# A state-space mixer's projections and scan merged into one block, with decays between the projections, W_out transposed during the norm and small parameters loaded during attention

## What was changed

The two blocks become one, with one set of PSUM tiles. W_out is loaded first and transposed before and between the first projections; its rows' memory is used again for the decays from the start (`eA`) and for `xdt`. B and C are projected and convolved first, z last. The repeats of dA, the differences, bounds and exponentials are put between the projections, by quarters of the heads. GpSimd multiplies both halves of `eA` by C, where VectorE and GpSimd took one half each. The Silu of z is taken at the end, over four tiles at a time. The last two row tiles of W_in are transposed between later projections. The seven loads of small parameters move to the queue just ahead of the last group of attention heads, and the loads of the first expert's weights follow the mask's.

```diff
+            load_mixer_parameters(sp, io, keep)
...
+def load_mixer_parameters(sp, io, keep):
+    column = lambda name: io[name].rearrange("(c p) -> p c", p=P)
+    sp.dma_start(keep.dtb[:], io["L0_attn_dt_bias"].partition_broadcast(P)).then_inc(keep.mix_par_in, 16)
+    sp.dma_start(keep.al[:], io["L0_attn_A_log"].partition_broadcast(P)).then_inc(keep.mix_par_in, 16)
+    sp.dma_start(keep.cw[:], io["L0_attn_conv_w"].rearrange("(c p) k -> p c k", p=P)).then_inc(keep.mix_par_in, 16)
+    sp.dma_start(keep.cb[:], column("L0_attn_conv_b"), allow_slow_non_contiguous=True).then_inc(keep.mix_par_in, 16)
+    sp.dma_start(keep.nw[:], column("L0_attn_norm_weight"), allow_slow_non_contiguous=True).then_inc(keep.mix_par_in, 16)
+    for k in range(P // HP):
+        src = io["L0_attn_D"].rearrange("(c k) -> k c", k=P // HP)[k].partition_broadcast(HP)
+        sp.dma_start(keep.dsk[k * HP:(k + 1) * HP, :], src, allow_slow_non_contiguous=True).then_inc(keep.mix_par_in, 16)
...
+def mixer(nc, io, keep):
...
+        old = keep.wo[:].rearrange("p m n -> p (m n)")
+        eA = old[:, 0:NH * P].rearrange("p (h l) -> p h l", h=NH)
+        xdt = old[:, NH * P:NH * P + NCH * DI].rearrange("p (c n) -> p c n", c=NCH)
+        xdd = un[:].rearrange("p t n -> p (t n)")
+        st = w[:].rearrange("p t n -> p (t n)")
+        ysq, yg = (keep.dAU[:, c].rearrange("p h l -> p (h l)").rearrange("p (k l) -> p k l", k=CT) for c in range(NCH))
...
+        ps_x = [p.ps(f"ps_xz{i}", [P, DM]) for i in range(3)]
+        ps_r = [p.ps(f"ps_rep{i}", [P, DM]) for i in range(3)]
+        ps_a = [p.ps(f"ps_ma{i}", [P, DM]) for i in range(2)]
...
+        ORDER = [BT, CTT] + list(range(CT)) + list(range(XT, XT + CT))
+        PAIRS = [CT // 2] + list(range(CT // 2))
...
         def _(sp):
+            sp.dma_start(keep.wo[:], io["L0_attn_W_out"].rearrange("(c p) n -> p c n", p=P)).then_inc(keep.w_out_in, 16)
             sp.dma_start(wdt[:], wv[(CT + XT) * P:, :]).then_inc(s["wd_in"], 16)
             for j in range(2):
                 sp.dma_start(w[:, j, :], mixer_rows(io, TURNED + j)).then_inc(w_in[j], 16)
-            sp.dma_start(cw[:], io["L0_attn_conv_w"].rearrange("(c p) k -> p c k", p=P)).then_inc(s["conv_in"], 16)
-            sp.dma_start(cb[:], io["L0_attn_conv_b"].rearrange("(c p) -> p c", p=P), allow_slow_non_contiguous=True).then_inc(s["conv_in"], 16)
-            sp.dma_start(dtb[:], io["L0_attn_dt_bias"].partition_broadcast(P)).then_inc(keep.mix_par_in, 16)
-            sp.dma_start(al[:], io["L0_attn_A_log"].partition_broadcast(P)).then_inc(keep.mix_par_in, 16)
-            sp.dma_start(keep.nw[:], io["L0_attn_norm_weight"].rearrange("(c p) -> p c", p=P), allow_slow_non_contiguous=True).then_inc(keep.mix_par_in, 16)
-            for k in range(P // HP):
-                src = io["L0_attn_D"].rearrange("(c k) -> k c", k=P // HP)[k].partition_broadcast(HP)
-                sp.dma_start(keep.dsk[k * HP:(k + 1) * HP, :], src, allow_slow_non_contiguous=True).then_inc(keep.mix_par_in, 16)
-            sp.dma_start(keep.wo[:], io["L0_attn_W_out"].rearrange("(c p) n -> p c n", p=P)).then_inc(keep.w_out_in, 16)
             for c in range(MC):
                 sp.dma_start(keep.mu[:, c], io["L0_ffn_mask_up_w"][:, c * P:(c + 1) * P, :].rearrange("g p i -> p g i")).then_inc(keep.mu_in, 16)
+            load_expert(sp, io, keep, 0, 0)
...
             for c in range(NCH):
                 pool.tensor_tensor(keep.dAU[:, c], bc(keep.dA[:, c, :], 2, P), bc(keep.tri[:], 1, NH), ALU.mult).then_inc(keep.dAU_ready, 1)
+            pool.wait_ge(s["xc_pairs"], 1)
+            for i in range(2):
+                pool.wait_ge(s["eA_ready"], 2 * i + 2)
+                part = slice(i * NH // 2, (i + 1) * NH // 2)
+                pool.tensor_tensor(eA[:, part], eA[:, part], bc(keep.xc[:, cols(CTT, 1)], 1, NH // 2), ALU.mult).then_inc(s["eA_scaled"], 1)
...
+            out_weights(0)
...
+            for k in range(1, 5):
+                out_weights(k)
...
+            read(0)
+            act.activation(t1[:], t1[:], ACT.Ln, bias=1.0).then_inc(s["l1"], 1)
+            read(1)
+            out_weights(5)
+            read(2)
+            out_weights(6)
+            read(3)
+            out_weights(7)
+            gate(0)
+            read(4)
+            read(5)
+            gate(1)
+            read(6)
+            read(7)
+            gate(2)
+            read(8)
+            read(9)
+            read(10)
+            rows_high(0)
+            decay(0)
+            act.wait_ge(s["dst_sub"], 1)
+            act.activation(dst[:], dst[:], ACT.Exp).then_inc(s["dst_ready"], 1)
+            read(11)
+            from_start(0)
+            read(12)
+            from_start(1)
+            rows_high(1)
+            read(13)
+            from_start(2)
+            read(14)
+            from_start(3)
+            decay(1)
+            read(15)
+            gate(3)
+            read(16)
+            gate(4)
+            read(17)
+            act.wait_ge(s["xz_read"], XT + CT)
+            for i in range(2):
+                part = slice(i * CT // 2 * LQ, (i + 1) * CT // 2 * LQ)
+                act.activation(keep.zs[:, part], keep.zs[:, part], ACT.Silu).then_inc(s["zs_ready"], 1)
+                act.wait_ge(s["st_ps"], 1)
+                act.activation(st[:, i * DM:(i + 1) * DM], ps_x[i][:], ACT.Copy).then_inc(s["st_ready"], 1)
...
+            conv(1)
+            conv(2)
+            dve.wait_ge(s["acs_ps"], 1)
+            dve.wait_ge(s["gt_ps"], NCH)
+            dve.wait_ge(s["bt_ps"], 1)
+            link(dve.tensor_copy(acs[:], ps_a[0][:, 4 * P - NCH * NH:].rearrange("p (c h) -> p c h", c=NCH)))
             for c in range(NCH):
-                act.wait_ge(s["seg_sub"], c + 1)
-                act.activation(seg[:, c], seg[:, c], ACT.Exp).then_inc(s["seg_exp"], 1)
-                if c == 0:
-                    act.wait_ge(s["dst_sub"], 1)
-                    act.activation(dst[:], dst[:], ACT.Exp).then_inc(s["dst_ready"], 1)
-                else:
-                    act.activation(eA[:], ps_r[:], ACT.Exp).then_inc(s["eA_ready"], 1)
-            act.wait_ge(s["st_ps"], 1)
-            for i in range(2):
-                act.activation(st[:, i * DM:(i + 1) * DM], ps_a[i][:], ACT.Copy).then_inc(s["st_ready"], 1)
-            act.wait_ge(s["zero_in"], 1)
-            act.wait_ge(keep.mix_par_in, 80)
+                dve.tensor_tensor(gt[:, c, :], ps_a[0][:, c * P:(c + 1) * P], keep.tri[:], ALU.mult).then_inc(s["gt_ready"], 1)
+            dve.tensor_copy(bt[:], ps_a[0][:, 2 * P:3 * P]).then_inc(s["bt_ready"], 1)
+            differences(0, 0)
+            differences(0, 1)
+            conv(3)
+            differences(0, 2)
+            differences(0, 3)
+            dve.wait_ge(s["rep_read"], 4)
+            at_most_zero(0)
+            dve.tensor_scalar(dst[:], dst[:], 0.0, None, ALU.add).then_inc(s["dst_sub"], 1)
+            conv(4)
+            rows_low(0)
+            for q in range(4):
+                differences(1, q)
+            at_most_zero(1)
+            rows_low(1)
+            weights(0)
+            inputs(0, 0)
+            inputs(0, 1)
+            dve.wait_ge(s["dst_ready"], 1)
+            dve.wait_ge(s["xdt_ready"], 2)
+            dve.tensor_tensor(xdd.rearrange("p (h e) -> p h e", e=HP), xdt[:, 0, :].rearrange("p (h e) -> p h e", e=HP),
+                              bc(dst[:], 2, HP), ALU.mult).then_inc(s["xdd_ready"], 1)
+            weights(1)
+            inputs(1, 0)
+            inputs(1, 1)
...
+            pe.wait_ge(keep.w_out_in, 16)
+            for k in range(3):
+                turn_out(k)
+            pe.wait_ge(s["wd_in"], 16)
+            for c in range(MC):
+                last = pe.transpose(ps_a[0][:, c * NH:(c + 1) * NH], wdt[:, c * P:(c + 1) * P], keep.ident[0:NH, 0:NH])
+            last.then_inc(s["wdT_ps"], 1)
+            pe.wait_ge(s["un_ready"], QT)
+            for c in range(MC):
+                for t in range(QT):
+                    last = pe.transpose(ps_x[c // 2][:, (c % 2) * LQ + t * P:(c % 2) * LQ + (t + 1) * P],
+                                        un[:, t, c * P:(c + 1) * P], keep.ident[:])
+                if c % 2:
+                    last.then_inc(s["uT_ps"], 1)
+            turn_out(3)
+            pe.wait_ge(s["ul_ready"], 2)
+            pe.wait_ge(s["wdl_ready"], 1)
+            for t in range(QT):
+                every = passes(uh, ul, wdh, wdl)
+                at = MC * NH + t * NH
+                for n, (a, b, c) in enumerate(every):
+                    last = pe.matmul(ps_a[0][:, at:at + NH], a[:, c, t * P:(t + 1) * P], b[:, c, :], start=n == 0, stop=n == len(every) - 1)
+            last.then_inc(s["dt_ps"], 1)
+            part(0)
+            turn_out(4)
+            part(1)
+            turn_out(5)
+            part(2)
+            turn_out(6)
+            part(3)
+            turn_out(7)
+            part(4)
+            part(5)
+            part(6)
+            cumulate()
```

(204 more changed lines are left out.)

207 lines of the change are left out of this document (47 added, 160 removed).

## The computation

```python
zxbcdt = jnp.einsum('bld,ed->ble', u, W_in)          # u = layernorm(x)
z, xBC, dt = zxbcdt[..., :DI], zxbcdt[..., DI:DI + D_XBC], zxbcdt[..., DI + D_XBC:]
xBC = silu(causal_conv1d(xBC, conv_w, conv_b))       # 4 taps
x, B, C = split(xBC)                                 # 1024, 128, 128
dt = softplus(dt + dt_bias)
dA = dt * -exp(A_log)
A_cs = jnp.cumsum(dA, axis=-1)                       # inside each chunk
Lmat = where(tril, exp(A_cs[..., :, None] - A_cs[..., None, :]), 0)
Y_diag = einsum('bclhn,bcshn,bhcls,bcshp->bclhp', C, B, Lmat, x * dt)
states = einsum('bclhn,bhcl,bclhp->bchpn', B, exp(A_cs[..., -1:] - A_cs), x * dt)
Y_off = einsum('bclhn,bchpn,bhcl->bclhp', C, prev_states, exp(A_cs))
y = Y_diag + Y_off + x * D
yg = y * silu(z)
y = yg * rsqrt(mean(yg * yg) + EPS) * norm_weight
x = residual + jnp.einsum('bld,ed->ble', y, W_out)
```

## Baseline

| what | value |
|---|---|
| time, median of 3 runs (lowest to highest) | 859.36 us (858.1 to 861.05) |
| profiled execution: time, span | 864.42 us, 862.7 us |
| mean granted TensorE clock | 0.895 |
| busy share: PE, DVE, ACT, POOL | 82%, 60%, 43%, 34% |
| norm of the mixer begins; first projection begins | 579.31 us, 587.57 us |
| loop over head pairs begins; router begins | 653.77 us, 682.75 us |

### One profiled run, no edit

One profiled execution on the slowest core, in us unless ns is written; L12 is line 12 of the kernel. 1 busy time (PEld: TensorE's weight loads), 2 busy tenths in 40 slices (PEclk: granted clock), 3 DMA queues, 4 the chain that ended last, 5 costly groups with the idle time before them and its releaser, 6 DMA issues. The chain is left out here.

```text
span 862.7 us, 13619 instructions
## 1 busy us (share of the span) xinstructions
PE 705.7 (82%) x5139; PEld 531.9 (62%) x5139; DVE 521.4 (60%) x922; ACT 373.5 (43%) x693; POOL 293.5 (34%) x240
## 2 busy tenths in 40 slices
PE   2856958999798996989978599859769677999997
PEld 2445836776466764667744366429735457899996
DVE  3773575676557775577755467034873344777674
ACT  1340443466454665546655356403333143434441
POOL 2010752768456685467854235500300100000000
PEclk9955966999799998999999789978988777999999
DMA  9712025222272212722218552014020202333410
GB/s 308 251 37 84 20 53 142 60 62 49 71 202 60 60 38 63 221 60 51 48 31 248 169 145 66 2 35 106 4 100 2 80 29 81 121 101 103 167 34 25
DMA packets 48207, 77.49 MB, mean 90 GB/s; under 512 B 15934, under 2 KB 28238, under 8 KB 47918
## 3 DMA queue, kind: packets, MB, share of 16 engines
q1 hardware_dynamic: 46238, 73.88, 30.3%
q10 hardware_dynamic: 1904, 2.74, 1.0%
HBM read 39.80 MB, written 5.24 MB: 52 GB/s over the span
## 5 line engine op out<-in xcount | busy, mean ns | idle before, releaser
L745 POOL TENSOR_TENSOR probs_pair_sum<-probs 128x512 f32<-128x512 f32 x128 | 166.7, 1320 | 187.7 <-PE ps_o L1052 171.0
L880 DVE TENSOR_REDUCE row_max<-ps_m 128x1 f32<-128x512 f32 (+1 forms) x256 | 169.5, 683 | 89.1 <-PE ps_m L1013 87.6
L801 ACT ACTIVATE probs<-ps_e 128x512 f32<-128x512 f32 x256 | 149.2, 599 | 148.5 <-PE ps_e L1029 146.3
L1013 PE MATMUL ps_m<-k_stack,q_group 96*128 96x512 f32 (+1 forms) x256 | 116.6, 468 | 15.2 <-DVE row_max L880 10.4
L1029 PE MATMUL ps_e<-q_group,k_stack 99*128 99x256 f32 x512 | 114.3, 308 | 14.8 <-DVE q_group L894 11.1
L1029 PEld LDWEIGHTS ps_e<-q_group,k_stack 99*128 99x128 f32 x512 | 92.4, 198 | 44.0 <-issue 13.5
L725 POOL TENSOR_TENSOR k_rstd<-k_var,minus_half 128x16 f32<-128x16 f32 x32 | 94.4, 2950 | 2.6 <-POOL k_var L722 0.2
L1042 PE MATMUL ps_o<-probs,v 128*32 128x256 f32 x1024 | 81.6, 411 | 0.0
L1013 PEld LDWEIGHTS ps_m<-k_stack,q_group 96*128 96x128 f32 x256 | 50.5, 202 | 47.7 <-DVE row_max L880 21.8
L1052 PE MATMUL ps_o<-probs_pair_sum,ones_hd 128*32 128x256 f32 x512 | 52.6, 399 | 3.1 <-POOL probs_pair_sum L745 3.1
L1042 PEld LDWEIGHTS ps_o<-probs,v 128*32 128x32 f32 x1024 | 31.8, 116 | 26.4 <-issue 8.2
(11 more groups left out here) (374 smaller groups left out, 1389.8 us busy)
## 6 DMA issues: line engine op xcount, KB each, us to landing
k_stack<-k_T_hi SPq DMA_DIRECT2D x128, 128.0 KB, 2.5
k_stack<-k_T_lo SPq DMA_DIRECT2D x64, 128.0 KB, 2.9
v<-v_new SPq DMA_DIRECT2D x12, 512.0 KB, 3.3
down_rows<-L_ffn_down_proj_w SPq DMA_DIRECT2D x8, 704.0 KB, 7.3
ctx_in<-ctx SPq DMA_DIRECT2D x8, 512.0 KB, 12.2
x<-L_attn_W_in SPq DMA_DIRECT2D x16, 256.0 KB, 3.0
gate_rows<-L_ffn_gate_proj_w SPq DMA_DIRECT2D x8, 512.0 KB, 4.0
up_rows<-L_ffn_up_proj_w SPq DMA_DIRECT2D x8, 512.0 KB, 5.2
```

The lines of the kernel that those rows point to most:

```text
L745: pool.tensor_tensor(prs[:, pair % 2, :], probs(n * UN + 2 * j), probs(n * UN + 2 * j + 1), ALU.add).then_inc(s["pair_ready"], 1)
L801: act.activation(probs(i), ps_e[u % 2][:], ACT.Exp).then_inc(s["p_ready"], 1)
L880: dve.reduce_max(mx[:, t, kb:kb + 1], ps_m[u % 2][:, 0:keys_in(kb)], AX.X).then_inc(s["mx_ready"], 1)
L1013: pe.matmul(ps_m[u % 2][:, 0:m], qg[0:3 * HD, h, t * P:(t + 1) * P], kst[h % 2][0:3 * HD, kb * BK:kb * BK + m], start=True, stop=True).the ...
```

## A guess before measuring

No one engine was taken to bound the mixer, two chains one behind the other, with VectorE setting the pace after dA. 859.4 - 6 (earlier loop) + 2 (parameter loads) gave 855 us, range 845 to 866.

## On the chip

Slower: a run takes 1.5% more time than it did.

The changed kernel takes 873.40 us (median of 4 runs, 871.84 to 874.13), the kernel before 859.45 us: a ratio of 1.0148, 95% interval 1.0118 to 1.0178. It is 14 us slower. The profiled execution took 874.13 us, its span is 872.4 us, and the mean granted clock is 0.891.

A forecast was written before the change was run, and what follows sets the result against it.

The forecast's parts named there:

- 6 us gained in the mixer: Mixer up to the loop over head pairs: the loop starts at 647 to 648 us instead of 653.8, a gain of 6.
- 2 us lost by the small parameter loads in attention: Attention's DMA queue: issue of the parameter loads and d_skip's 10.9 us hold up key stores; 2 us allowed.
- the worst case, attention without slack: Attention: 11 us of landing and 5 of issue stretch it whole, +16, about 869 us; slower overall had chance 0.20.
- the first projection 9 us later and dA 2 us later: Mixer's front: TensorE waits for W_out, then transposes and dt's products; first tile about 9 us later, dA about 2.
- the early dA: Mixer's front: with B and C first, dA is ready only about 2 us later than in the kernel before.
- about 42 us: Mixer from dA to the loop: VectorE sets the pace, some 24 us of its work remaining after the third convolution pair.
- GpSimd's 7.3 us over dA: Mixer after dA: GpSimd's work still stops VectorE; six taps took 5.8 us beside it and 2.5 alone.
- Its scaling of `eA`, for which 5 us were allowed: Mixer before the loop: about 5 us more of VectorE time where GpSimd scales eA.

## Review

### Why the prediction was wrong

The prediction was 855 us, 4 us faster, in a range of 845 to 866, with a chance of 0.20 for slower; measured were 873.4 against 859.45, a ratio of 1.0148 (1.0118 to 1.0178). Its sum had two terms: 6 us gained in the mixer and 2 us lost by the small parameter loads in attention. In the two profiles the loads cost 12.6 us, and the mixer lost 0.9 instead of gaining 6. Both terms failed, that of the loads by more.

**The cause.** The seven small parameter loads, put into the DMA queue just ahead of the keys and W_in rows of attention's last group, make TensorE and all behind it wait 21.5 us for the first of those rows instead of 8.9. That is 12.6 of the 14 us. With these loads put behind the group instead, and nothing else changed, the wait was 8.3 us and the kernel took 860.6 us beside 862.1 for the kernel before (0.9988, 0.9956 to 1.0020).

**The step that failed: "I allow 2 us" for the loads.** The prediction saw the mechanism (issue time and D's slow landing hold up key stores in one queue) and priced the worst case, attention without slack, at 16 us, which gave 869 us. It then allowed 2 us and gave no reason, and its range, up to 866, left out its own worst case. The trace of the kernel before spoke against slack: TensorE was already waiting 8.9 us at that very place, for the W_in rows that stand behind the keys in that queue. In the changed kernel these rows were issued 8.7 us later relative to the load ahead of them, and the wait ended 3.4 us later after that issue (12.1 us after it, 8.7 before). The price of 16 was too high because it added all issue times and D's landing, and not all of that reaches the wait. With D alone ahead of the group the wait grew by 6.8 us, with the other five alone by 1.6, since most of their issue passes while earlier loads still move; together they cost more than the sum of the two, 12.6, because D is then issued last, 8.2 us after the load of x that stands ahead of them all, instead of 0.6.

**The step that was missized: the gain of 6 us in the mixer.** It fell short by 3.6 us up to dA, at the mixer's front, and by 3.6 from dA to the loop. At the front, the prediction put the first projection 9 us later and dA 2 us later; measured against the norm's start they came 11.3 and 5.6 us later. TensorE stood 11.3 us waiting for W_out, which landed 9.1 us after its issue, not 7.7; the transposes that then came first, and the products for dt, stood ahead of the first projection, and those products took 3.6 us instead of 2.6. From 606.60 to 612.80 us, after 1.7 us of work at 1.00, the granted clock was 0.50, which is 1.2 GHz, the lower of TensorE's two levels (the upper is 2.4): four matmuls of the first projection took 1.05 us, where the kernel before had 0.63. The kernel before has such a stretch too, 0.56 for 3.5 us, only later, after its products for dt; the 2.7 us more at the lower level cost some 1.1 us, an estimate from 1.05 against 0.63. ScalarE also lost time by its own order: dt's last step ended at 609.6 us, but the exponential of it came at 613.0, behind the scaling of a W_out tile that TensorE transposed only after the first projection.

These lines of the changed kernel's timeline show that order; the first is the last step of dt, the second the scaling with its wait for the transposes, the third the exponential:

```profile
609.37 0.19 DVE L1471 TENSOR_TENSOR dt_tmp<-dt_tmp,dt 128x32 f32<-128x32 f32 x1
...
612.33 0.78 ACT L1306 ACTIVATE w_out_T<-ps_rep,zero,norm_w 128x512 f32<-128x512 f32 x1 [6.38 <-PE ps_rep L1533]
613.00 0.22 ACT L1348 ACTIVATE dt_tmp<-dt_tmp 128x32 f32<-128x32 f32 x1
```

One wait on the way to dA is gone with the moved loads. In the kernel before, VectorE stood 5.6 us ahead of adding the bias to dt until the parameters had landed, D last; in the changed kernel it waits for dt alone. The prediction did not see this wait; it put the early dA down to projecting B and C first. The two additions, before and after:

```profile
599.14 0.19 DVE L1358 TENSOR_TENSOR dt<-dt,dt_bias 128x32 f32<-128x32 f32 x1 [5.60 <-DMA d_skip<-L_attn_D]
608.71 0.19 DVE L1468 TENSOR_TENSOR dt<-ps_ma,dt_bias 128x32 f32<-128x32 f32 x1 [3.92 <-PE ps_ma L1619]
```

**What was partly right.** From dA to the loop the prediction had about 42 us (dA 2 us later than at 603.4, the loop at 647.5) instead of 50.4; measured were 45.7, so of 8.3 us foretold here 4.7 came. VectorE waited 4.2 us for the last repeat of dA, and TensorE, after the loop's first four matmuls at 662.24, 1.4 us for the copy of the state, whose second half ScalarE took up only behind the second half of the Silu of z. The prediction had neither wait. GpSimd's 7.3 us over dA stopped VectorE as foretold: four taps took 5.0 us beside it and 1.7 alone. Its scaling of `eA`, for which 5 us were allowed, cost only 1.6 (one multiplication of weights took 3.90 us beside it, 2.29 alone); its first half ran while VectorE had nothing to do. The loop and all behind it kept their time (28.98 and 28.97 us).

**The gain was there, behind the front.** With the parameter loads behind the group, W_out loaded behind W_dt and its transposes, with ScalarE's scaling, moved between the first projections, dA was ready 21.1 us after the norm, the loop began 64.7 us after it (74.5 before), and the kernel took 853.7 us: 0.9883 of the time before (0.9832 to 0.9934), 6.9 us less than with the loads moved alone. So the changed mixer's gain was given back at its front, by making an in-order TensorE wait for 2 MB that no product used until the loop, some 65 us later.

**What stays open.** D's 1024 elements pass at some 105 to 110 packets a us, alone in the queue as well, where those of the other five loads pass at up to 1800. That is near a sixteenth, as if D went through one of the 16 DMA engines; but the traces name no engine, so this is a guess, and why the loads behind D do not move beside it for most of that time is not shown. The account of why D and the other five cost more together rests on one profile of each. Whether the order of ScalarE's work alone, or that of the two loads alone, would have helped was not tried.

### What to carry to other kernels

Don't take a small load to be free where something behind it in its queue is awaited: before moving one, look for an engine that already waits for a DMA there, and price the load by its landing time with single elements and not by its bytes. Here seven small loads, the 4 KB of D in single elements the dearest of them, cost 12.6 us ahead of an awaited load and nothing that was measured behind it. Work moved to a "free" place at the head of an in-order engine's list makes all that follows wait for its operand; put it behind the first work that needs nothing new. When a large rearrangement shows no change, compare the stages one by one: here 10.4 us won in two stages hid 11.3 lost in one.

### What the runs showed of the hardware that was not expected

Two loads of 2 KB in elements of 4 bytes took 9.3 to 12.9 us to land (the median of the two), in attention and in the mixer alike (10.9 before), and 9.6 with nothing behind them. The zeros of the DMA view hide them: 843 and 874 packets passed in 8 us, at 4.6 and 4.8% of the 16 engines' time, and in the changed kernel the loads behind them moved next to nothing meanwhile. The number of elements alone does not make a load slow: the load of norm_w, 4 KB in single elements as D's two together, landed 3.8 us after its issue where D had long landed, and five other small loads ahead of the group lengthened the wait by 1.6 us only. The issue of a small load itself can block: conv_b's took 4.0 us and norm_w's 1.8 on the queue when earlier loads were still moving, beside 0.5 to 0.7 for the others, and 1.6 and 0.4 us in the mixer of the kernel before.
